# Shared experts of a mixture layer: the inner channels of a batch in three parts (96, 128, 128) instead of four of 88

### What is the reference?

```python
def _moe_block(x2d, wg_router, w_gate, w_up, w_down, ws_gate, ws_up, ws_down):
    ...
    g = jnp.einsum('ecd,edf->ecf', xe, w_gate)
    u = jnp.einsum('ecd,edf->ecf', xe, w_up)
    ye = jnp.einsum('ecf,efd->ecd', jax.nn.silu(g) * u, w_down)
    y_tok = ye[flat_idx, safe_pos] * vmask
    y = jnp.sum(y_tok.reshape(T, TOP_K, D) * topk_w[..., None], axis=1)
    sh = jax.nn.silu(x2d @ ws_gate) * (x2d @ ws_up) @ ws_down
    return y + sh
```

### Which lines change?

The 352 rows of the shared down weights are laid out as one part of 96 rows and two of 128. Job 0 of a batch turns channels 0 to 95 and multiplies them; job 1 turns channels 96 to 223 and 224 to 351, of which the first 80 lie in the h slot of job 0, and multiplies both. The write of h for a later job 0 therefore waits for the turns of the job 1 ahead of it. The weights come in two transfers in place of one.

```diff
+HEAD = SHARED * FE - 2 * P
...
-        h_t = sb("h_t", [FH, 2, 2, P])
+        h_t = sb("h_t", [P, 2, 2, P])
...
+        def parts_of(s):
+            if not shared(s):
+                return [(s % 2 * FE + k * FH, FH) for k in range(2)]
+            return [(0, HEAD)] if expert_of(s) == 0 else [(HEAD + k * P, P) for k in range(2)]
+
+        h_flat = h[:, :, :].rearrange("p s f -> p (s f)")
...
-            sp.dma_start(keep.shared_down[:, :, :, :], w.down_e[EXPERTS:].rearrange("e (k p) n -> p e k n", p=FH)).then_inc(shared_in, 16)
+            sp.dma_start(keep.shared_down[0:HEAD, 0, :], w.down_e[EXPERTS, 0:HEAD, :]).then_inc(shared_in, 16)
+            sp.dma_start(keep.shared_down[:, 1:3, :],
+                         w.down_e[EXPERTS:].rearrange("e f n -> (e f) n")[HEAD:, :].rearrange("(k p) n -> p k n", p=P)).then_inc(shared_in, 16)
...
-                    return keep.shared_down[:, expert_of(s):expert_of(s) + 1, k, :]
+                    return keep.shared_down[0:HEAD, 0:1, :] if expert_of(s) == 0 else keep.shared_down[:, 1 + k:2 + k, :]
...
-                    for k in range(2):
-                        mm = pe.transpose(ps_h[slot][0:FH, k * P:(k + 1) * P], h[:, slot, k * FH:(k + 1) * FH], keep.identity[:, :])
+                    for k, (at, width) in enumerate(parts_of(s - 2)):
+                        mm = pe.transpose(ps_h[slot][0:width, k * P:(k + 1) * P], h_flat[:, at:at + width], keep.identity[:, :])
...
-                        pe.wait_ge(shared_in, 2 * 16)
-                    for k in range(2):
-                        mm = pe.matmul(ps_y[y % 2][:, 0:D].unsqueeze(1), h_t[:, j % 2, k, :], down_weights(j, k),
-                                       start=(k == 0 and first), stop=(k == 1 and last_one))
+                        pe.wait_ge(shared_in, 3 * 16)
+                    parts = parts_of(j)
+                    for k, (at, width) in enumerate(parts):
+                        mm = pe.matmul(ps_y[y % 2][:, 0:D].unsqueeze(1), h_t[0:width, j % 2, k, :], down_weights(j, k),
+                                       start=(k == 0 and first), stop=(k == len(parts) - 1 and last_one))
...
-                    act.activation(h_t[:, slot], ps_h[slot][0:FH, 0:2 * P].rearrange("p (k n) -> p k n", k=2), ACT.Copy).then_inc(h_t_ready, 1)
+                    parts = parts_of(s - 2)
+                    act.activation(h_t[0:parts[0][1], slot, 0:len(parts)],
+                                   ps_h[slot][0:parts[0][1], 0:len(parts) * P].rearrange("p (k n) -> p k n", k=len(parts)),
+                                   ACT.Copy).then_inc(h_t_ready, 1)
...
-                    after(dve, h_turned, s - 2)
+
+                    after(dve, h_turned, s - 1 if s >= 3 and shared(s - 3) and expert_of(s - 3) == 0 else s - 2)
```

More of the change, by code:

```diff
@@ L1908, in build @@
             keep.w_gu = sb("w_gu", [P, EXPERTS, KE, 2 * FE])
-            keep.shared_down = sb("shared_down", [FH, SHARED, 2, D])
+            keep.shared_down = sb("shared_down", [P, 3, D])
             keep.jobs = sb("jobs", [1, ROUTED_JOBS], U32)
```

### Where does the old version spend its time?

One profiled execution on the slowest core, in us unless ns is written; L12 is line 12 of the kernel. 1 busy time (PEld: TensorE's weight loads), 2 busy tenths in 40 slices (PEclk: granted clock), 3 DMA queues, 4 the chain that ended last, 5 costly groups with the idle time before them and its releaser, 6 DMA issues. The chain is left out here.

```text
span 1404.3 us, 25297 instructions
## 1 busy us (share of the span) xinstructions
PE 1241.6 (88%) x7208; PEld 793.4 (56%) x7208; DVE 827.7 (59%) x2197; ACT 639.2 (46%) x1769; POOL 625.2 (45%) x717
## 2 busy tenths in 40 slices
PE   2689989984589999999999999997999999999998
PEld 1234444431256666666656566665677777777776
DVE  6778888862356666667666666654433333433345
ACT  1156666773245554545555555543333333333332
POOL 4333434421233345545554445443315556655651
PEclk9999999996689999999999999999999999999999
DMA  8334444413997011020200000001936666666656
GB/s 300 95 97 115 111 101 104 106 35 94 352 351 244 5 48 51 28 66 29 68 22 25 25 29 28 25 24 41 343 89 105 107 105 108 106 106 105 109 90 194
DMA packets 140821, 146.91 MB, mean 105 GB/s; under 512 B 13523, under 2 KB 132915, under 8 KB 140435
## 3 DMA queue, kind: packets, MB, share of 16 engines
q1 hardware_dynamic: 116627, 114.74, 28.4%
q0 software_dynamic: 24064, 30.57, 12.9%
HBM read 68.70 MB, written 76.16 MB: 103 GB/s over the span
## 5 line engine op out<-in xcount | busy, mean ns | idle before, releaser
L1828 POOL DMA_INDIRECT token_sums<-h_results,h_rows x128 | 197.4, 1542 | 162.4 <-DVE h_results L1807 90.0
L525 ACT ACTIVATE probs<-ps_prob 128x512 f32<-128x512 f32 x256 | 148.9, 597 | 88.6 <-PE ps_prob L293 86.6
L448 DVE TENSOR_REDUCE top<-ps_score 128x2 f32<-128x512 f32 x256 | 169.2, 684 | 18.6 <-PE ps_score L293 16.4
L1660 PE MATMUL h_ps_gu<-w_gu,h_x_t 128*128 x512 | 172.9, 460 | 0.0
L1673 ACT ACTIVATE h_act_gate<-h_ps_gu 128x176 f32<-128x176 f32 x160 | 50.8, 318 | 258.9 <-PE h_ps_gu L1660 258.9
L1790 DVE TENSOR_TENSOR h_h<-h_ps_gu,h_act_gate 128x176 f32<-128x176 f32 x160 | 54.7, 342 | 157.0 <-ACT h_act_gate L1673 157.0
L1650 PE MATMUL h_ps_y<-w_down,h_h_t 88*128 x512 | 134.5, 385 | 0.0
L976 PE MATMUL g_ps_proj<-w_q,g_x_t 128*128 128x512 f32 x256 | 122.2, 600 | 9.6 <-ACT g_values L1359 9.6
L1031 PE MATMUL g_ps_x<-w_o,g_out_t 128*128 128x256 f32 x512 | 121.2, 380 | 0.7 <-ACT g_out_t L1379 0.7
L1342 ACT ACTIVATE g_probs<-g_ps_score,g_bias 128x128 f32<-128x128 f32 x256 | 90.7, 376 | 62.9 <-DVE g_bias L1174 62.9
L768 POOL DMA_INDIRECT expert_rows<-r_xn,r_send_row x96 | 99.6, 1037 | 38.8 <-issue 24.4
(11 more groups left out here) (221 smaller groups left out, 2512.4 us busy)
## 6 DMA issues: line engine op xcount, KB each, us to landing
expert_rows<-empty SPq DMA_DIRECT2D x3, 6800.0 KB, 45.7
h_rows<-expert_rows SPq DMA_DIRECT2D x128, 136.0 KB, 2.5
stack_scratch<-parts SPq DMA_DIRECT2D x192, 64.0 KB, 2.0
w_gu<-in_d_gu SPq DMA_DIRECT2D x32, 352.0 KB
q_stack<-stack_scratch SPq DMA_DIRECT2D x32, 192.0 KB, 3.3
k_stack<-stack_scratch SPq DMA_DIRECT2D x32, 192.0 KB, 4.2
expert_rows<-empty SPq DMA_DIRECT2D x1, 5848.0 KB, 24.1
w_down<-in_d_down SPq DMA_DIRECT2D x8, 704.0 KB
```

The costliest lines, as they stand in the source:

```text
L448: dve.tensor_reduce(top[:, b % 2, half, j, 2 * couple:2 * couple + 2], ps_score[j][:, :].rearrange("p (k n) -> p k n", k=2), AX, ALU.max). ...
L525: act.activation(probs[:, couple % 2, half, j], ps_prob[j][:, :].rearrange("p (k n) -> p k n", k=2), ACT.Exp, scale=float(HD0) ** -0.5).th ...
L1660: mm = pe.matmul(ps_gu[s % 2][:, 0:2 * FE].unsqueeze(1), x_t[:, (turns(s) - 1) % 2, k, :], up_weights(s, k), start=(k == 0), stop=(k == KE ...
L1828: pool.indirect_dma_start(keep.sums[n % 2][:, :], bass.IndirectOffsetOnAxis(ap=rows[:, n % ROWS_AHEAD, :].bitcast(U32)[:, ROW_TOKEN:ROW_TO ...
```

### What were the times without the change?

| what | before |
|---|---|
| median of the runs | 1409.57 us |
| the profiled execution, its own time | 1407.17 us |
| its span in the trace | 1404.3 us |
| PE busy over the span | 1241.6 us (88%) |
| DVE busy | 827.7 us (59%) |
| ACT busy | 639.2 us (46%) |
| PE, down products of the shared jobs (L1650) | 128 instructions, 32.8 us busy |
| PE, down products of the routed jobs (L1650) | 512 instructions, 134.5 us busy |
| PE, turns of h, all jobs (L1638) | 320 instructions, 61.2 us busy |
| ACT, copies of turned h, all jobs (L1686) | 160 instructions, 59.4 us busy |

### What was expected?

TensorE was taken to set the pace in the shared experts' stage; 0.54 us saved per batch gave 5.1 us early plus 2.7 us late, 7.8 us in sum, for a predicted 1401.7 us, range 1399.6 to 1405.0 us.

### Did it help?

New time over old: 0.9949, so faster.

The changed kernel took 1401.03 us (median of 6 runs, 1397.75 to 1408.32), the kernel before 1409.23 us (6 runs, 1408.49 to 1414.46): a ratio of 0.9949 with a 95% interval of 0.9928 to 0.9970, that is 7.2 us less (4.2 to 10.1).

What follows compares the result with a forecast made beforehand.

Steps and rivals of the forecast that it cites:

- a product costs the same with 96 or 128 rows as with 88: Shared experts' stage on TensorE: turn 0.11 us and down product 0.43 us stay the same at 88, 96 or 128 rows.
- the early batches would give 5.4 us less some 0.3, 5.1 in all: Ten early batches ahead of the routed jobs: 10 x 0.54 = 5.4 us; first steps and routing work may keep 0.3.
- of the six late batches only about five would count, 2.7 us: Late batches: about five count, 2.7 us; after batch 14's product the end hangs on VectorE's additions, 1.23 us each.
- the write of h, which now waits for the turns that read its slot, would be free by the time SiLU is done: Next batch's h: turns end at 1378.67, its write starts at 1378.85 anyway behind SiLU, 0.18 us of room.
- the other half of the argument: Added wait in the shared jobs: TensorE needs the newly written h only a step later.
- the loop through TensorE: New wait closes a loop each batch, 1.1 us against 0.54 gained: 9 us more, 1418.6 us; slower by over 0.5%: 0.03.
- the gather of the routed experts' sums might hold up VectorE: Late stage: the 7.14 us gather doesn't come earlier while additions needing it do; a small loss is possible.
- The sum was 7.8 us: Whole kernel: early 5.1 us plus late 2.7 us gained, the routed jobs between untouched.

### Why was the prediction right in its sum, and where it was not?

The main cause: in the shared jobs TensorE is the only engine without idle time (busy 46.75 of 47.00 us among the early ones before the change), and the change takes one turn (0.11 us) and one down product (0.43 us) out of its stream for each of 16 batches. A batch took 4.76 us before and 4.22 us after, and the kernel 1409.23 and 1401.03 us. Doing the 96-channel part twice, which puts the two instructions' work back and keeps all else, gave 4.76 us a batch and 1409.64 us; leaving one turn and one product of each batch out of the kernel before gave 4.21 us and 1400.84 us (the kernel before took 1409.01 and 1408.70 us beside these two).

- That a product costs the same with 96 or 128 rows as with 88: right, 0.43 us in each trace, and 0.11 us for a turn. By the Trainium skill, page "TensorE: Matmul & The Clock Gate", section "Why this matters for your kernels", a single product takes as long with 32 rows of contraction as with 128; the traces agree for 88, 96 and 128 rows.
- That the early batches would give 5.4 us less some 0.3, 5.1 in all: right in mechanism, somewhat too much in size, and the whole of it can't be read from one pair of traces. From the third batch's turn to the first routed job the gain was 4.06 us, where eight products and nine turns fewer make 8 x 0.43 + 9 x 0.11 = 4.43 us. Most of what is missing is one wait: ScalarE had to load its tables twice (1.28 us each) for the last batch's routing, so SiLU and the h behind it came late, and the turn of h at 1000.81 us began 0.49 us after the turn of tokens ahead of it, where the same two had begun 0.21 us apart in the kernel before: 0.28 us of standing, which the shorter steps had laid bare. The kernel with one turn and one product left out stood as long at that place (4.12 us gained), so it isn't the new wait. One more turn and product lie in the stage's first 10 us, where the changed kernel's longer spell at the lower clock hides them; with one turn and one product left out of the kernel before, whose clock came back as early as in that kernel, these took 9.29 us against 9.88. The last product lies behind the first routed job's gate and up product, and there another 0.28 us of standing were laid bare. So the routing work and the joint with the routed jobs kept about 0.56 us, not 0.3.
- That of the six late batches only about five would count, 2.7 us: right. The late stretch became 2.83 us shorter in the changed kernel, and 2.82 us with the count lowered there alone. From the end of batch 14's product the last additions and stores took 8.17 us before and 8.19 us after.
- That the write of h, which now waits for the turns that read its slot, would be free by the time SiLU is done: right for the late jobs, where no wait for the turns is seen. In the early jobs that step missed: five times the turns were the last to end VectorE's wait, 6.3 us in all. In four of these the routing's small products stand ahead of the turns. What held is the other half of the argument, that TensorE needs this h only a step later: the kernel before with this wait added wrote h 0.3 to 0.7 us later in four places and yet took 1407.34 us against 1408.70 us, with its early jobs at 41.47 us as without it. So the loop through TensorE, by which the kernel would have become 9 us slower, didn't close.
- That the gather of the routed experts' sums might hold up VectorE: it did, 1.6 us in two waits, and cost nothing, since the late batches still took 4.22 us each.

The sum was 7.8 us, which from 1409.57 us gives 1401.8 us (the forecast says 1401.7). The ratio says 7.2 us (4.2 to 10.1), the medians 8.2 us. The two undisturbed stretches of the trace say 4.06 + 2.83 = 6.9 us; with 0.59 us for the first 10 us of the stage, as the kernel with the turn and the product left out had it, that is 7.5 us. That the median came within 0.7 us of the forecast is partly luck, as its interval is 6 us wide. The span of the one profiled execution, 6.8 us shorter, agrees only by chance this well: 0.78 us of it came from ahead of the stage, and the first 10 us of the stage lost 1.09 us, where the clock was low for longer. What is not settled is the total to better than 3 us: single runs of the kernel before ranged from 1403.58 to 1424.26 us in the later comparisons, more than the gain.

### What carries over to other kernels?

Where TensorE is full and the contraction is cut in parts of less than 128 rows, the price of a product here was that of its moving columns, not of its rows (88 to 128 alike, though not 48): count the parts. Joining the channels of two jobs to save one part in four is worth its share of the stream even if it ties two buffers, as long as the full engine needs the later-written buffer later still: here the new wait ended last in five places and cost nothing. When runs scatter by more than the gain, compare stretches between the same two instructions. The early and the late shared jobs took 41.47 to 41.53 and 28.52 to 28.54 us in three kernels with the full number of turns and products (the one before, the same with the added wait, and the changed one with its 96-channel part done twice), whose medians differ by up to 2.3 us; but the routed jobs between them scattered by 0.5 us over all seven kernels (329.96 to 330.49 us), and the first 10 us of the stage by more, with the clock.

### What did the runs show of the hardware?

Products of 48 rows among products of 128 rows cost 0.19 us on entering and 0.19 us on leaving, though each takes no longer by itself; 88, 96 and 128 rows mixed without any such cost. So four parts of 48, 48, 128 and 128 made a batch 5.14 us, longer than four of 88 (4.76 us). At both edges the load of weights started in the same hundredth of a us as the product that needed it (1374.16 and 1375.22 us), where ahead of the 128-row products behind them it started 0.10 and 0.21 us early (1376.84 for 1376.94, 1377.60 for 1377.81). The turns that make the 48-row parts took 0.11 us each, like the others. The Trainium skill, page "TensorEngine Tiling (Array Packing)", section "Key Properties", says that a change of the tiling mode drains the engine, and under "When to Use Tiling" it puts contractions of up to 64 rows with row tiling. The added time at both edges agrees with that; that the 48-row products ran in such a mode is argued from the page, as no row names the mode. No run here has parts between 48 and 88 rows, so where the cost begins stays open.

TensorE's clock at the stage's head was at its lower level (1.2 GHz) for lengths that differed between traces around the same idle 2.08 us, and the first 10 us or so of the stage took 9.88, 9.95 and 11.41 us in three kernels with the same early instructions. The Trainium skill, page "TensorE: Matmul & The Clock Gate", section "What's actually happening", says that one kernel has a different number of slow products at its start from run to run. These three agree in kind, though their slow products stand behind an idle stretch within the kernel.
